# Scores from six products of bf16 parts in 96 rows instead of eight in 128

## What was changed

The products of second with third part (1 x 2 and 2 x 1) are left out, as 2 x 2 was before; six are left, so that the operands have 96 rows. The order of the products in the rows is now q0k1, q0k2, q0k0, q1k0, q2k0, q1k1. The copies of each part for q lie at the rows `Q_AT`, for k at `K_AT`: three of part 0, two of part 1, one of part 2, in one DMA for each part as before. The scratch tensor and the tiles `qs` and `ks` shrink with `NP3`.

```diff
-TERMS = [(0, 0), (0, 1), (0, 2), (1, 0), (1, 1), (1, 2), (2, 0), (2, 1)]
-NP3 = len(TERMS)
+Q_AT = (slice(0, 3), slice(3, 6, 2), slice(4, 5))
+K_AT = (slice(2, 5), slice(0, 6, 5), slice(1, 2))
+NP3 = 6
 KR = HD * NP3
...
-                g = slice(a, NP3, 3) if n else slice(3 * a, min(3 * a + 3, NP3))
+                g = (K_AT if n else Q_AT)[a]
                 k = len(range(NP3)[g])
                 load(d_p[b % 2][n], sc_qk[b, n, mt, g].rearrange("i p s -> p i s"), parts[b % 2][n][:, a:a + 1, mt, :].broadcast_to([128, k, S]))
```

## The computation

```python
h = gelu(einsum('bsh,bhi->bsi', x, Wi[expert_idx]) + bi)
y = layernorm(h @ Wo[expert_idx] + bo + x, 1e-12) * gamma + beta
x = layernorm(y) * (1 + scale) + shift          # scale, shift from the timestep
q, k, v = x @ Wq + bq, x @ Wk + bk, x @ Wv + bv # 16 heads of 16
scores = einsum('bhqd,bhkd->bhqk', q / sqrt(16), k) + attention_bias
scores = where(src_mask, -inf, scores)
x = x + (einsum('bhqk,bhkd->bhqd', softmax(scores), v) @ Wo + bo)
out = x + gelu2((layernorm(x) * g2 + beta2) @ W1 + b1) @ W2 + b2
```

## Baseline

| | before |
|---|---|
| median of 3 runs | 1008.79 us |
| the profiled execution's own time (span) | 1008.3 us |
| TensorE busy, of the span | 984.2 us, 98% |
| VectorE busy | 840.8 us, 83% |
| ScalarE busy | 749.6 us, 74% |
| GpSimd busy | 690.6 us, 68% |
| granted TensorE clock in every stretch | 1.00 |
| moved by DMA, whole span | 275.26 MB |
| moved by DMA, 300 to 780 us | 176.98 MB, 369 GB/s |
| loads of q and of k | 64 each, 256 KB each |
| stores of parts | 64 of 384 KB, 32 of 256 KB |
| score matmul (128 rows, 512 columns, bf16), record / weight load | 381 ns / 98 ns mean |

### Profiler output for the unedited kernel

How to read it: one execution, slowest core, us unless ns; L and a number is a source line. 1 busy time by engine, 2 the same in 40 slices (tenths; PEclk the granted TensorE clock), 3 DMA queues, 4 the chain that set the end, 5 groups by cost and what they waited for, 6 DMA issues and landing times.

```text
span 1008.3 us, 19654 instructions
## 1 busy us (share of the span) xinstructions
PE 984.2 (98%) x6746; PEld 735.4 (73%) x6746; DVE 840.8 (83%) x1984; ACT 749.6 (74%) x1234; POOL 690.6 (68%) x365
## 2 busy tenths in 40 slices
PE   8999999999899999999999999999999899999998
PEld 7879988999565565656656565656666699999898
DVE  6699999997968999999999999999999655555653
ACT  7754576546689999999999999999999544444444
POOL 2666766764257988989989899998988744444210
PEclk9999999999999999999999999999999999999999
DMA  8748778879999999999999999999999522221001
GB/s 276 273 132 295 259 253 302 311 249 332 368 300 406 387 390 377 384 390 360 392 367 362 370 354 395 374 352 365 348 354 272 140 86 67 75 75 42 22 22 42
DMA packets 141412, 275.26 MB, mean 273 GB/s; under 512 B 19954, under 2 KB 76018, under 8 KB 141186
## 3 DMA queue, kind: packets, MB, share of 16 engines
q1 hardware_dynamic: 140882, 273.93, 76.9%
q10 hardware_dynamic: 432, 0.07, 0.0%
HBM read 222.03 MB, written 51.92 MB: 272 GB/s over the span
## 4 chain that ended last, share of the span: by engine, by line
PE 85%; DVE 5%; ACT 4%; DMA 4%; issue 1%; SPq 1%; POOL 0%; DVEq 0%; ACTq 0%; POOLq 0%
PE psT L734 20%; PE psH L618 17%; PE psO L618 16%; PE psV L747 11%; PE psS L723 11%; PE psQ L618 4%; DMA t_ks<-sc_qk 3%; PE psS L721 2%; PE psA L618 2%; DVE t_y L1104 1%; ACT t_chf L1021 1%; ACT t_cTh L846 1%; SPq L280 1%; PE psX L771 1%; DMA t_wi_f<-in_L_cond_Wi 1%
## 5 line engine op out<-in xcount | busy, mean ns | idle before, releaser
L1507 POOL TENSOR_TENSOR t_bt<-t_bt,t_mb 128x1024 f32<-128x1024 f32 x198 | 418.7, 2149 | 49.7 <-DMA t_bt<-in_fside_Bx16xSxS 49.4
L1288 DVE CUSTOM_DVE_ANT_0 t_bt<-psS,t_bt 128x512 f32<-128x512 f32 x512 | 338.1, 686 | 30.5 <-PE psS L723 29.3
L956 ACT ACTIVATE t_bt<-t_bt,t_nm 128x512 f32<-128x512 f32 x512 | 346.0, 721 | 4.5 <-DVE t_nm L1288 4.5
L734 PE MATMUL psT<-t_idf,t_bt 128*128 128x128 f32 x2048 | 308.9, 273 | 1.1 <-ACT t_bt L956 0.9
L734 PEld LDWEIGHTS psT<-t_idf,t_bt 128*128 128x128 f32 x2048 | 249.8, 141 | 67.5 <-ACT t_bt L956 19.2
L723 PE MATMUL psS<-t_ks,t_qs 128*128 128x512 bf16 x512 | 195.1, 381 | 4.4 <-DMA t_ks<-sc_qk 4.2
L846 ACT ACTIVATE t_pt<-psT 128x512 f32<-128x512 f32 x268 | 159.6, 596 | 25.0 <-PE psT L734 24.4
L1298 DVE COPY t_pt<-psT 128x512 f32<-128x512 f32 x244 | 167.3, 686 | 2.6 <-PE psT L734 2.6
L747 PE MATMUL psV<-t_pt,t_vs 128*17 128x512 f32 x1024 | 134.2, 598 | 0.0
L723 PEld LDWEIGHTS psS<-t_ks,t_qs 128*128 128x128 bf16 x512 | 49.9, 98 | 91.3 <-DVE t_nm L1288 83.4
L883 ACT ACTIVATE psH<-psH,t_bi 128x512 f32<-128x512 f32 x64 | 42.4, 662 | 71.6 <-PE psH L618 68.4
(11 more groups left out here) (185 smaller groups left out, 1951.3 us busy)
## 6 DMA issues: line engine op xcount, KB each, us to landing
t_bt<-in_fside_Bx16xSxS SPq DMA_DIRECT2D x256, 512.0 KB, 7.3
sc_qk<-t_parts SPq DMA_DIRECT2D x64, 384.0 KB, 6.6
t_qs<-sc_qk SPq DMA_DIRECT2D x64, 256.0 KB, 6.0
t_ks<-sc_qk SPq DMA_DIRECT2D x64, 256.0 KB, 7.1
t_wo_f<-in_L_cond_Wo SPq DMA_DIRECT2D x8, 1024.0 KB, 6.0
sc_qk<-t_parts SPq DMA_DIRECT2D x32, 256.0 KB, 8.0
t_wi_f<-in_L_cond_Wi SPq DMA_DIRECT2D x7, 1024.0 KB, 8.3
sc_v<-t_v SPq DMA_DIRECT2D x8, 544.0 KB, 8.4
```

What stands on the lines that cost most here:

```text
L734: ins = e.transpose(psT[turned_bank(n)][:, kk, :], bt[u % NB][:, t, kk * 128:(kk + 1) * 128], idf[:, :])
L956: e.activation(p, p, ACT.Exp, bias=nm[:, n % NR:n % NR + 1], scale=-1.0).then_inc(a_exp, 1)
L1288: e.tensor_tensor_reduce(bt[u % NB][:, t, :], s, bt[u % NB][:, t, :], -1.0, 3.0e38, ALU.add, ALU.min, nm[:, n % NR:n % NR + 1]).then_inc(v ...
L1507: e.tensor_tensor(bt[u % NB][:, hs, :], bt[u % NB][:, hs, :], mb[b % 2][:, hs, :], ALU.add).then_inc(g_M, 1)
```

## Measured

Slower: a run takes 4.6% more time than it did.

The changed kernel takes 1054.14 us (median of 5 runs, 1053.15 to 1062.38) against 1008.74 us of the kernel before (5 runs); the ratio is 1.0455, with a 95% interval of 1.0419 to 1.0491. The forecast was 1003.8 us, with a range from 996 to 1009.5.

The account below looks back on a forecast made before the run. The prediction took TensorE's nearly unbroken chain, not transfers, to bound the attention stage. From 1008.8 us it took off only 5 us of early waits, giving 1003.8 us, with a range from 996 to 1009.5 us.

Parts of the forecast that it names:

- TensorE's work unchanged: Attention stage: a score product streams 512 columns with 128 or 96 rows, so 0.22 us again, its weight load hidden.
- a saving of bytes alone: Attention stage, 300 to 780 us: smaller loads of q and k and fewer stores save about 8.4 of 177 MB, 5%.
- 5 us of TensorE's early waits: Attention stage before 500 us: transfers disturb TensorE, about 6 us lost; less traffic was to take back 5 us.
- TensorE keeps its rate with the queues at 1.00: Attention stage: full queues don't set the pace, so the 24 us that less traffic could be worth was not counted.
- The stage ahead of attention: TensorE is 97 to 100% busy on projections there, so 7 MB less of stores was to gain nothing.
- the last stage: The stage behind attention was to be untouched by the change.
- The way to slower that was named: Attention stage: 96-row operands cost TensorE 0.02 us more for each of 512 scores, giving 1014 us; slower overall had chance 0.08.
- Two smaller figures: Attention stage: second part's stores going from three or two copies to two; 24 us as the saving if transfers set the pace.

## Review

### Why the prediction was wrong

The main cause of the 4.5% is the loads of q and k that go to 96 partitions instead of 128. They lower the rate of all transfers in the attention stage from 366 to 318 GB/s, and that stage, which went at TensorE's pace with its queues full before, becomes bound by transfers: it takes 570.1 us instead of 526.7. In the kernel before with only the score product in 96 rows the time was 1011.4 us (ratio 1.0008); with the loads to 96 partitions added and nothing else it was 1063.4 us (ratio 1.0511).

- The forecast had TensorE's work unchanged, 0.22 us of the chain for a score product (one matmul of 128 queries by 512 keys) in 96 rows as in 128: right. The product alone in 96 rows changed nothing (1.0008, interval 0.9993 to 1.0023), the chain still shows 0.22 us, and the weight load took 98 ns in the kernels before and after.
- It took the change in transfers as a saving of bytes alone, about 8.4 of 177 MB, and took 5 us of TensorE's early waits off the time for it: this is the step that failed. It counted bytes and took the rate of the queues as given, so that slower transfers had no term in the sum. The bytes did fall, from 193.3 to 181.9 MB in the stage. But the rate fell from 366 to 318 GB/s, and a load of 192 KB to partitions 0 to 95 cost more than one of 256 KB to 128: among loads of the attention bias (512 KB each, to 128 partitions) and with no computation beside it, 1.35 against 0.99 us. There are 128 such loads in the kernel. 128 x 0.36 = 46 us, an estimate from that run, is near the 43.4 us by which the stage grew; the nearness is partly luck, as the scatter of the run allows 23 to 70 us (128 x 0.18 to 128 x 0.55) and the estimate supposes that the transfers had no room before.
- It read that TensorE keeps its rate with the queues at 1.00: true of the kernel before, but it hid how little room there was. At 366 GB/s transfers kept up with TensorE, at about 0.96 us for each score tile and what belongs to it, with queues that showed 1.00 already. The 181.9 MB of the changed stage at the 318 GB/s that they now got are 572 us; at 366 they would be 497. A share of 1.00 was no measure of room on either side.
- The stage ahead of attention was to gain nothing from fewer stores, and the last stage to stay as it was: right within 1.3 us. They took 252.3 us against 252.9, and 230.0 against 228.7.
- The way to slower that was named, 0.02 us more for each score in TensorE, didn't happen, by the same run at 1.0008. Slower transfers weren't among the ways, with a chance of 0.08 for all of them.
- Two smaller figures were off, and the sum used neither. The second part was stored in three copies for q and for k alike, not in three or two; and 8.4 MB at the 369 GB/s of that stretch are 22.8 us, not 24.

Could it be only that the last load of k comes too late for the score product that needs it? In the trace it looks like that: TensorE's wait for k rose from 7.8 to 53.3 us. With the loads of q and k issued up to nine score tiles earlier that wait fell to 8.8 us, and the kernel still took 1051.6 us (ratio 1.0410), at 320 GB/s, waiting for bias tiles instead. The rate is what binds.

Why partitions 0 to 95 are slow is shown in part. In the mix of loads without computation, the same 96 rows spread as three of every four partitions cost 0.74 us, against 1.35 us (one load) and 1.30 us (three loads) within 0 to 95. The packets of the bias loads beside them stayed short with the spread form (90th percentile 167 ns) and grew long with the dense ones (274 to 281 ns). In the kernel with eight products and three loads of 32 partitions in place of each load of q or k, spread loads beat dense ones by 20.3 us (1072.5 against 1092.8 us), with as many issues and bytes; part of that may be the clock, as two runs at the same mean clock differ by 11.6 us. The Trainium skill, page "SBUF — State Buffer", section "Door 1: The DMA port swizzle", says that DMA reaches the partitions through 16 ports, with 0 to 63 on eight of them and 64 to 127 on the other eight. By that rule, partitions 0 to 95 put eight rows on each of eight ports and four on each of the rest, and the spread form six on each. For the spread form this run agrees: six rows on a port against the eight of a 128-partition load, three quarters of 0.99 us, is an estimate of 0.74 us, as measured. By the busiest port alone, though, a dense load would cost 0.99 us by the same estimate, as one of 128 partitions does, and it measured 1.35 us; so another part of the price is not explained by counting rows. That part may be how the rows are dealt to the 16 DMA engines, a guess. The Trainium skill, page "DMA: Bandwidth & Descriptors", section "The descriptor swizzle", says that in a transfer to 128 partitions each engine writes one port alone. The trace's records don't name an engine or a port, so no run here shows it. Spread loads didn't bring the kernel back: at 1072.5 us (ratio 1.0630) it was still slower than with single loads to 0 to 95 (1063.4 us, ratio 1.0511). In both kernels with three loads of 32 partitions SyncE had three times the issues, 24 of 0.62 us at the median for each 32 score tiles, and that is the likely reason, but no run brought a spread load to the kernel without them. There the bias packets stayed long as well (90th percentile 249 ns), unlike in the run of loads alone. That is open; one difference is that the kernel's spread loads read every fourth row of the scratch tensor, where the loads alone read rows in a block.

The granted clock played a small part at most, and TensorE's busy time in the stage rose by 12.7 us with it. It fell to 1.2 GHz for 27 us of the attention and last stages together, where it had stood at 2.4 GHz throughout; one fall came right after a stretch of 6.8 us in which TensorE was busy for only 3.2, waiting for k. If all of those 27 us had been TensorE's to set, that would be 14 us. But the kernel with earlier loads had only 17 us of it in its profiled execution and was only 2.6 us shorter, and one of its runs, with a mean clock of 0.998, took 1050.9 us.

### What to carry to other kernels

Going from 128 to 96 rows in a matmul's operands was worth nothing to TensorE here, and it cost the transfers more than their bytes saved. Before cutting a tile from 128 partitions to 96, price the load among the loads it runs with, not by itself: alone it was nearly as cheap as its bytes (70.8 us to 92.6 for 60 loads). And where the DMA share is 1.00 while another engine sets the pace, take the transfers as a second bound with no known slack, and ask of a change whether it keeps their rate, not only whether it cuts their bytes.

### What the runs showed of the hardware

- With one small load to every two 128-partition bias loads, a load to partitions 0 to 95 added 1.35 us to the mix, one to 128 partitions 0.99 us, and 96 partitions spread over all 128, in three loads, 0.74 us. That is one execution, with 4.9 us between its two phases of the first kind (16 loads each).
- Loads to 0 to 95 lengthen packets of others: in the changed kernel the 90th percentile of the 4 KB bias packets went from 167 to 271 ns, with the median at 159 and 164 ns; in loads alone from 168 ns to between 274 and 281.
- 60 loads of 2 KB per partition on their own ran at only 168 GB/s, 1.54 us each, and their packets took 174 ns where the same packets among bias loads took about 105 ns. What limits them there is open.
- A DMA issue to 32 partitions, every third or fourth, took SyncE 0.62 us at the median (300 to 780 us), one to 96 or 128 contiguous partitions 0.43 and 0.45 us. Whether it is the step or the number of partitions isn't told apart.
